# Gate values per block of 512 tokens, first transfers in order of need, expert weights rounded in four pieces

## The edit

The gate values are made block by block: a `tanh_b` (ScalarE) and a `gates` step (VectorE) per 512 tokens, and a shared chunk's output waits for those of its own block and, as before, for the last `rope`. VectorE clears the first half of `k_z` before its first step; GpSimd no longer clears the second half at the start but in a step `zero` after the last `rope`, and the zeros for the scatter area follow from it (`fill`). The transfers of the shared weights on ScalarE's queue wait until all of x has landed. The expert weights start after the last saved block; `low_e` is made in four pieces. The scatter steps no longer wait in the plan for the last `low_e`. The plan's costs and biases are new, and with them the order of all steps.

```diff
+E_PARTS = 4
-LANDS = {"load_e": 6000.0, "save_e": 6000.0, "raw_e": 3000.0}
-BIAS = {"ffn": 8000.0, "ffn_late": -400.0, "lead": 0.85, "score": 3000.0, "score_first": 400.0, "early": 0.0}
+LANDS = {"fill": 8000.0, "load_e": 6000.0, "save_e": 6000.0, "raw_e": 3000.0}
+BIAS = {"later": 1500, "shared": 0, "ffn": 2000, "ffn_late": 0, "lead": 0.8, "score": 1500, "score_first": 200, "early": 0}
...
+LATER = ("low_e", "scatter", "take_e", "zero")
+SHARES_PORT = ("stats", "norm", "rope")
...
         if kind == "scatter":
-            return [("route", 4), ("low_e", E - 1)]
+            return [("route", 4), ("fill",)]
...
         if kind == "raw_e":
-            return of("low_e", n - 1) + [("split_low", PIECES_GU + PIECES_DN - 1)]
+            return of("low_e", E_PARTS * n - 1) + [("split_low", PIECES_GU + PIECES_DN - 1), ("save", NB - 1, KINDS - 1)]
...
+        if kind == "zero":
+            return [("rope", NB - 1, KINDS - 1)]
...
-            return [("rest", c, tiles_of(c) - 1), ("route", 2)] + ([("save_y", c - 2)] if c - 2 >= SHARED else [])
+            return [("rest", c, tiles_of(c) - 1), *([("gates", c // 2), ("rope", NB - 1, KINDS - 1)] if c < SHARED else [])] + ([("save_y", c - 2)] if c - 2 >= SHARED else [])
...
+            if kind in SHARES_PORT:
+                ready = max(ready, clock["pool"])
...
+            if kind in LATER:
+                order += BIAS["later"]
...
+            act.wait_ge(s_x[NB - 1], 16)
             for n in range(LANDINGS):
                 act.dma_start(landed(n), piece_of(a["wgu"], a["wdn"], n)).then_inc(s_ws[n], 16)
...
+                if step[0] == "tanh_b":
+                    b = step[1]
+                    tiles = slice(TPB * b, TPB * (b + 1))
+                    after(act, s_logit, ("logit", b))
+                    nc.scalar.activation(gate[:, 0, tiles], lg[:, tiles, E], ACT.Tanh, scale=0.5).then_inc(s_tanh_b, 1)
...
                     if c < SHARED:
+                        after(act, s_gates, ("gates", c // 2))
                         if c == 0:
-                            after(act, s_route, ("route", 2))
                             after(act, s_rope, ("rope", NB - 1, KINDS - 1))
...
+            nc.vector.memset(k_z[:, 0, :, :].rearrange("p h t -> p (h t)").bitcast(F32), 0.0).then_inc(s_kz, 1)
             for step in steps:
```

More of the change, by code:

```diff
@@ L58 @@
 N_BLOCKS = len(BLOCKS)
-LAST_BLOCKS = [qb for g, qb in BLOCKS if g == KV_HEADS - 1]
+FIRST_OF = [min(b for b, (h, _) in enumerate(BLOCKS) if h == g) for g in range(KV_HEADS)]
+LAST_OF = [max(b for b, (h, _) in enumerate(BLOCKS) if h == g) for g in range(KV_HEADS)]
+COMPLETE = sorted((max(b for b, (_, q) in enumerate(BLOCKS) if q == qb), qb) for qb in range(NB))
+LAST_BLOCKS = [qb for _, qb in COMPLETE]
 FETCHES = [(TPB * qb + t, s) for qb in LAST_BLOCKS for t in range(TPB) for s in range(TOP)]
@@ L133, in length @@
     return ns
[L136 to L143, removed]
+COST = {"negate": 1000, "causal": 645, "turn_max": 230, "join": 530, "out": 500, "turn_out": 440, "divide": 640,
+        "gate": 4 * 118, "up": 4 * 118, "tanh": 300, "silu": 330, "hidden": 332, "high": 300, "low": 730,
+        "down": 3 * 118, "rest": 3 * 118, "chunk_out": 560, "stats": 2400, "root": 250, "norm": 1800, "xpose": 620,
+        "store_xt": 690, "rope": 1150, "evac": 590, "xround": 1000, "vstore": 560, "logit": 400, "route": 2700,
+        "tanh_b": 200, "gates": 100, "softmax": 300, "rank": 250, "split": 800, "split_low": 1800, "take_e": 1150,
+        "low_e": 2800 / E_PARTS + 60, "raw_e": 500, "raw_s": 1000, "save_e": 500, "zero": 3600, "fill": 1000, "ones": 1800,
+        "load_group": 480 * 2 * GROUP, "scatter": 980, "load_e": 1500, "load_x": 500, "turn_x": 225, "take_x": 500,
+        "save_y": 500, "fetch": 1000, "mix": 400, "load_xe": 500, "lift": 480, "lifted": 900, "project": 450,
+        "at": 480, "resid": 400, "final": 650, "store": 500}
+LATER = ("low_e", "scatter", "take_e", "zero")
+SHARES_PORT = ("stats", "norm", "rope")
 def plan():
@@ L166, in plan @@
         "vstore": ("dve", [("vstore", b) for b in tokens]), "logit": ("dve", [("logit", b) for b in tokens]),
+        "tanh_b": ("act", [("tanh_b", b) for b in tokens]), "gates": ("dve", [("gates", b) for b in tokens]),
         "rope": ("dve", [("rope", b, n) for b in tokens for n in range(KINDS)]),
@@ L175, in plan @@
         "raw_e": ("sp", [("raw_e", e) for e in range(E)]), "take_e": ("act", [("take_e", e) for e in range(E)]),
-        "low_e": ("pool", [("low_e", e) for e in range(E)]), "save_e": ("sp", [("save_e", e) for e in range(E)]),
-        "ones": ("sp", [("ones",)]),
+        "low_e": ("pool", [("low_e", e, n) for e in range(E) for n in range(E_PARTS)]), "save_e": ("sp", [("save_e", e) for e in range(E)]),
+        "zero": ("pool", [("zero",)]), "fill": ("sp", [("fill",)]), "ones": ("sp", [("ones",)]),
         "load_group": ("sp", [("load_group", g) for g in range(1, KV_HEADS)]),
@@ L205, in plan @@
     early_kinds = ("stats", "root", "norm", "xpose", "store_xt", "proj", "evac", "xround", "vstore", "logit", "rope",
-                   "save", "route", "softmax", "rank", "split", "split_low", "ones", "load_group", "scatter")
+                   "save", "route", "softmax", "rank", "split", "split_low", "fill", "ones", "load_group", "tanh_b", "gates")
     late_kinds = ("lift", "lifted", "project", "at", "resid", "final_dve", "final_pool")
@@ L209, in plan @@
     nth = {s: n for _, queue in streams.values() for n, s in enumerate(queue)}
-    clock = {"pe": 0.0, "dve": 0.0, "act": 0.0, "pool": 6000.0, "sp": 0.0}
+    clock = {"pe": 0.0, "dve": 0.0, "act": 0.0, "pool": 5500.0, "sp": 0.0}
     done = {}
@@ L244, in needs @@
             return [("proj", step[1], 2 * KINDS + 1)]
+        if kind == "tanh_b":
+            return [("logit", step[1]), ("root", 1)]
+        if kind == "gates":
+            return [("tanh_b", step[1])]
         if kind == "rope":
@@ L268, in needs @@
         if kind == "low_e":
-            return of("take_e", n)
+            return [("take_e", step[1])]
         if kind == "save_e":
-            return of("low_e", n)
+            return [("low_e", n, E_PARTS - 1)]
+        if kind == "zero":
+            return [("rope", NB - 1, KINDS - 1)]
+        if kind == "fill":
+            return [("zero",)]
         if kind == "ones":
-            return [("raw_e", E - 1)]
+            return [("fill",)]
         if kind == "load_group":
             g = step[1]
-            return [("ones",), *streams["save"][1]] if g == 1 else [("out", 4 * (g - 1) - 1)]
+            return [("ones",), *streams["save"][1]] if g == 1 else [("out", LAST_OF[g - HALF])]
         if kind == "turn_max":
@@ L281, in needs @@
             ready = [("load_group", g)] if g else [("save", b, m) for b in range(qb + 1) for m in range(2)]
+            ready += [("vstore", qb)]
             return of("turn_max", step[1] - AHEAD) + ready
@@ L302, in needs @@
             c = step[1]
-            return [("scatter", NT - 1, TOP - 1)] + ([("turn_x", c - 2)] if c - 2 >= SHARED else [])
+            return [("scatter", NT - 1, TOP - 1), ("low_e", E - 1, E_PARTS - 1)] + ([("turn_x", c - 2)] if c - 2 >= SHARED else [])
         if kind == "turn_x":
@@ L345, in needs @@
             mixed = [("mix", *FETCHES[TOP * TPB * (n + 1) - 1])]
-            return [("divide", 12 + n)] + ([("project", n - 1, 1)] if n else []) + mixed
+            return [("divide", COMPLETE[n][0])] + ([("project", n - 1, 1)] if n else []) + mixed
         if kind == "lifted":
@@ L373, in plan @@
                 ready = 7000.0
-            if kind == "split":
-                ready = 9000.0 + 500 * n
+            if kind == "split" and n < LANDINGS:
+                ready = 12000.0 + 1000 * n
             if kind in M_KINDS:
@@ L390, in plan @@
             order = start + ns - length(step)
+            if kind in ffn_kinds and step[1] < SHARED:
+                order -= BIAS["shared"]
             if kind in ffn_kinds:
@@ L564, in build @@
         s_zero, s_vone = sem("s_zero"), sem("s_vone")
+        s_kz, s_tanh_b, s_gates = sem("s_kz"), sem("s_tanh_b"), sem("s_gates")
         s_fill, s_ones = sem("s_fill"), [sem(f"s_ones{n}") for n in range(HALF)]
@@ L656, in _ @@
             sp.dma_start(ranks[:, :], a["ranks"]).then_inc(s_rank, 16)
-            sp.wait_ge(s_zero, 1)
+            sp.wait_ge(s_kz, 1)
             for h in range(GROUP):
@@ L660, in _ @@
                     .then_inc(s_ones[0], 16)
[L662 to L667, removed]
             for step in steps:
@@ L695, in _ @@
                     else:
-                        sp.wait_ge(s_low_e, e)
+                        sp.wait_ge(s_low_e, E_PARTS * e)
                     sp.dma_start(raw_e, a["wex"][e]).then_inc(s_raw_e, 16)
@@ L699, in _ @@
                     e = step[1]
-                    sp.wait_ge(s_low_e, e + 1)
+                    sp.wait_ge(s_low_e, E_PARTS * (e + 1))
```

(53 more changed lines are left out.)

## What the kernel has to compute

```python
xn = layernorm(x)                                  # 2048 tokens, HID 256
# attention: 16 heads, 4 key/value heads, D 16, causal, bfloat16
q, k, v = rope(xn @ Wq + bq), rope(xn @ Wk + bk), xn @ Wv + bv
p = softmax(where(causal, q @ k.T * D ** -0.5, min))
att = (p @ v) @ Wo
# feed-forward in float32: 8 experts of 176, two per token, and a shared expert of 704
top_w, top_i = top_k(softmax(xn @ gate_w.T), 2);  top_w /= sum(top_w)
moe = sum over the two of top_w * (silu(xn @ w_gate[e]) * (xn @ w_up[e])) @ w_down[e]
shared = (silu(xn @ sw_gate) * (xn @ sw_up)) @ sw_down * sigmoid(xn @ shared_gate_w)
out = x + att + moe + shared
```

## Baseline

| what | before |
|---|---|
| time, median of 3 | 696.95 us |
| the profiled execution's own time / its span | 698.64 us / 696.9 us |
| busy: PE, DVE, ACT, POOL | 598.0, 525.9, 453.3, 223.9 us |
| PE in the chain that ended last | 61% (DVE 20%, ACT 7%) |
| PE busy in 0 to 105 us | 57.0 us |
| PE busy in 210 to 550 us (clock 1.00) | 329.2 of 340 us |
| PE busy in 640 to 697 us (clock 0.75) | 36.4 us |
| last `rope` ends / gate values of all tokens done | 80.8 / 91.8 us |

### Profiler output for the unedited kernel

The page is one execution under the profiler, slowest core; times in us unless marked ns, Lnnn a source line. Parts: engine busy times, 40 slices in busy tenths (PEclk is TensorE's granted clock), DMA queues, the critical chain, the costliest instruction groups (busy, mean ns, idle before and its releaser), DMA issues.

```text
span 696.9 us, 11769 instructions
## 1 busy us (share of the span) xinstructions
PE 598.0 (86%) x3858; PEld 346.6 (50%) x3924; DVE 525.9 (75%) x1151; ACT 453.3 (65%) x966; POOL 223.9 (32%) x253
## 2 busy tenths in 40 slices
PE   0287759988999999999999999999999998988782
PEld 0273443441466666666665656655566553333331
DVE  6758878999678887888768787778777778997011
ACT  1365641640177868677787786777878677978881
POOL 8441333477321211311212123211212125762221
PEclk9999975995699999999999999999999999999885
DMA  9334765551100000010055543655533532322001
GB/s 320 155 98 118 252 213 170 161 196 51 53 1 3 1 0 2 8 32 8 14 178 188 175 149 120 169 175 182 186 106 110 169 103 71 105 68 62 22 24 60
DMA packets 33387, 74.53 MB, mean 107 GB/s; under 512 B 4896, under 2 KB 25120, under 8 KB 28976
## 3 DMA queue, kind: packets, MB, share of 16 engines
q1 hardware_dynamic: 29920, 65.79, 28.9%
q0 software_dynamic: 2560, 6.30, 3.0%
q10 hardware_dynamic: 848, 1.70, 0.7%
HBM read 48.74 MB, written 24.51 MB: 105 GB/s over the span
## 4 chain that ended last, share of the span: by engine, by line
PE 61%; DVE 20%; ACT 7%; issue 6%; DMA 2%; POOL 2%; SPq 1%; POOLq 0%; ACTq 0%; DVEq 0%
PE ps_m L1269 16%; PE ps_e L1289 15%; PE ps_gu L1337 11%; DVE mx L1097 10%; PE ps_d L1355 9%; PE ps_o L1303 4%; ACT prob L874 4%; PE ps_m L1272 2%; DMA x_t<-scr_y,place 1%; PE ps_m L1312 1%; DVE work L1141 1%; DVE x_in L985 1%; DVE y_all L1025 1%; DVE work L1149 1%; DVE mean_b L968 1%
## 5 line engine op out<-in xcount | busy, mean ns | idle before, releaser
L1097 DVE TENSOR_REDUCE mx<-ps_m 128x1 f32<-128x512 f32 (+3 forms) x640 | 364.8, 606 | 45.4 <-PE ps_m L1272 19.9
L874 ACT ACTIVATE prob<-ps_e 128x512 bf16<-128x512 f32 (+3 forms) x640 | 315.5, 536 | 94.6 <-PE ps_o L1303 63.0
L1269 PE MATMUL ps_m<-k_z,q_st 128*128 128x512 bf16 (+3 forms) x603 | 215.4, 372 | 24.5 <-DVE mx L1097 18.3
L1289 PE MATMUL ps_e<-qte,k_z 128*128 128x512 bf16 (+3 forms) x614 | 205.2, 357 | 14.9 <-ACT prob L874 11.1
L807 POOL TENSOR_TENSOR h_lo<-work,h_hi 128x256 fp32r<-128x256 f32 x94 | 68.3, 731 | 269.4 <-ACT h_hi L899 269.1
L1269 PEld LDWEIGHTS ps_m<-k_z,q_st 128*128 128x128 bf16 x640 | 61.1, 97 | 126.5 <-DVE mx L1097 107.6
L1289 PEld LDWEIGHTS ps_e<-qte,k_z 128*128 128x128 bf16 x640 | 60.7, 97 | 90.8 <-ACT prob L874 68.2
L1141 DVE SCALAR_TENSOR_TENSOR work<-work,ps_gu 128x256 f32<-128x256 f32 x94 | 39.1, 416 | 49.4 <-ACT work L892 48.9
L1337 PE MATMUL ps_gu<-x_r,ws_gu 128*128 128x256 f32 x384 | 71.2, 318 | 1.7 <-DVE work L1149 1.5
L801 POOL TENSOR_SCALAR_AFFINE_SELECT prob<-prob 128x512 bf16<-128x512 bf16 x64 | 41.1, 643 | 97.5 <-ACT prob L874 97.2
L892 ACT ACTIVATE work<-ps_gu 128x256 f32<-128x256 f32 x94 | 36.0, 384 | 48.9 <-PE ps_gu L1337 45.9
(11 more groups left out here) (132 smaller groups left out, 545.4 us busy)
## 6 DMA issues: line engine op xcount, KB each, us to landing
we<-scr_w SPq DMA_DIRECT2D x23, 1216.0 KB, 5.9
scr_w<-we SPq DMA_DIRECT2D x8, 1216.0 KB, 7.3
scr_y<-land SPq DMA_DIRECT2D x23, 256.0 KB, 6.1
land<-in_wex SPq DMA_DIRECT2D x8, 608.0 KB, 4.7
scr_s<-k_z SPq DMA_DIRECT2D x2, 1472.0 KB, 9.8
land<-scr_s SPq DMA_DIRECT2D x23, 128.0 KB, 2.1
x_in<-in_x SPq DMA_DIRECT2D x8, 256.0 KB, 3.9
out<-y_all SPq DMA_DIRECT2D x8, 256.0 KB, 2.1
```

Of the source, the lines that this page charges most:

```text
L874: nc.scalar.activation(prob[:, n % P_RING, off:], ps_e[:, n % E_BANKS, off:], ACT.Exp, scale=SCALE).then_inc(e_exp, 1)
L1097: nc.vector.tensor_reduce(mx[:, i % TPB, h, kb:kb + 1], ps_m[:, slot % M_BANKS, 0:width(i, kb)], AX.X, ALU.max).then_inc(m_free, 1)
L1269: mm = pe.matmul(bank, q_st[:, g % HALF, i * P:(i + 1) * P], k_z[:, g % HALF, h, kb * BLK:kb * BLK + w], start=True, stop=kb < qb)
L1289: mm = pe.matmul(ps_e[:, n % E_BANKS, off:], k_z[:, BLOCKS[b][0] % HALF, h, j * P:(j + 1) * P], qte[:, b % QTE_RING, off:], start=True, st ...
```

## Timing with the edit

Faster: a run takes 3.2% less time than it did.

The changed kernel takes 674.22 us (median of 4 runs, 674.02 to 674.48), beside 696.85 us for the kernel before in the same comparison: a ratio of 0.9682, with a 95% interval of 0.966 to 0.9705, or 22.6 us less. The profiled executions' spans are 671.8 us and 696.9 us. One part of the change stands in the diff alone: for the kinds in `LATER` the plan adds 1500 ns to the value by which it ranks its ready steps, so that other ready steps go ahead of scatters, expert weights and clearing.

A forecast was written before the change was run, and what follows sets the result against it. The prediction took TensorE to bound the kernel from 210 us on, so the gain had to come earlier: 5 us for the start, 4 for the gates, 10 for the scatters, 19 off 697, giving 678 us, range 662 to 694.

The forecast's parts named there:

- the start: Before the first projections: with GpSimd's memset moved and shared weights behind x, VectorE's chain gets 5 us shorter, perhaps 8.
- the gate values: First shared output waits for the last rotation (80.8 us), not the routing (91.8 us): feed-forward up to 11 us sooner, counted 4.
- the scatters: GpSimd's row, 134.82 to 175 us: spreading scatters and rounding pieces between low parts of hidden tiles recovers 10 us.
- a loss of 19.6 us of full-speed work: TensorE at 105 to 122 and 157 to 175 us: 15.4 us of busy time times clock in 35 us; half recovered.
- the clearing would cost little: After the last rotation: clearing and filling fall beside the scatter stage and cost little, coming before the second group.
- weaker biases: Last attention blocks run alone at half clock, filler used early: two 17 us stretches, about 706 us; chance of slower 0.09.

## Looking back

### Why the prediction was right, and which of its terms were wrong

The time was forecast at 678 us, in 662 to 694, and came out at 674.2 us. The sum was 5 us for the start, 4 us for the gate values and 10 us for the scatters, 19 us in all; measured were 22.6 us. The direction and the main place were right: the prediction looked for the gain in the first 210 us, where TensorE is poorly used. Up to 105 us, where the start and the gate values should have helped, TensorE did no more than before (54.7 us of full-speed work before, 55.0 us after); in 105 to 210 us it did 96.4 us and not 73.2 us. So the term for the scatters was half of what they gave, the start gave half of its term, and the gate values gave nothing.

**The main cause is the row of scatters on GpSimd.** Before the change all 32 stood in one row from 134.8 to 175 us. Behind it stood first two causal masks, which the second attention pass needs, and then the low parts of hidden tiles, which the feed-forward needs. So both stood still: no feed-forward matmul starts between 152.9 and 184.9 us, and ScalarE is idle from 152.0 to 184.3 us. TensorE does not wait for GpSimd in this time, only for VectorE, since the plan, which simulates the row, had put little but score matmuls there. With the spreading of the scatters put alone into the kernel before, it took 678.7 us against 698.0 us: 19.3 us, most of the gain. With the deferral taken out of the changed kernel, it took 686.9 us against 674.2 us, and the row was back, from 80 to 121 us, with TensorE at clock 0.50 in 105 to 122 us. That the two figures differ because the row stands elsewhere, and beside other work, in the two orders is argued and not shown. A long row need not do harm: in the changed kernel 15 scatters still stand together from 106.9 to 125.5 us, and TensorE, with other work ready, kept clock 1.00 there. That the expert weights held up ScalarE was the strongest rival: with only scatters and clearing deferred, the kernel took 674.0 us, so in the new order their place does not matter.

The prediction charged to the row a loss of 19.6 us of full-speed work in two half-clock stretches, 105 to 122 and 157 to 175 us, and halved it to 10 us, because VectorE is nearly full there and its maxima would only move. That step failed in three ways. First, the maxima did not move: with the scatters spread alone, VectorE took 27 of them in 157 to 175 us and 28 before, while TensorE did other work between them (108 matmuls and not 35), and the stretch was recovered whole, 17.4 us of full-speed work for 7.7 us. Second, the 35 us behind the row, at clock 0.82 before, were left out of the sum: VectorE had room there (26.1 of 35 us busy), and TensorE went from 27.1 to 34.5 us. Third, the stretch of 105 to 122 us was not the row's: the first scatter came at 134.8 us, and with the scatters spread alone this stretch kept clock 0.61 and gained 1.4 us. That half of the two stretches came out near what they gave together (9.7 and 1.4 us) is luck.

What keeps TensorE at half clock in 105 to 122 us of the kernel before stays open. Its list holds little but score matmuls there, and ScalarE waits 7.5 us for an expert weight and then 8.8 us for TensorE. In the changed kernel, whose whole order is new, the stretch is at clock 1.00.

Each scatter occupies GpSimd for 0.96 us and comes every 1.26 us. The Trainium skill ("DMA: Bandwidth & Descriptors", section "SWDGE vs HWDGE vs iDMA") says that for a transfer issued by GpSimd a core of that engine computes the descriptors; the busy time in this trace fits that, and no run here looks inside it.

**The start was forecast at 5 us and is worth some 2.5 us.** With the old start put back and the order kept, the kernel took 676.8 us, 2.5 us more; the intervals overlap, so even that is not clear of the noise. The mechanism was right at its beginning: the first transposes come at 14.9 us and not at 23.1 us, 8.2 us earlier where 5 us, perhaps 8, was forecast. What failed is the step from there to the end of the run. Against the old start in the same order the gain is 9.8 us at the first transposes, 4.8 us at the last rotation, and 3.1 us at the end of the routing's second part. In this last step the clearing, moved behind the last rotation, makes VectorE wait again: one operation on 4 columns takes 2.75 us beside GpSimd's memset and 0.16 us without it. The prediction said that the clearing would cost little there; it came with the loss of a third of what was left, since the routing's chain on VectorE begins at that very point. The Trainium skill ("SBUF — State Buffer", section "Who interferes with whom") says that VectorE in a two-port mode and GpSimd share a pair of ports, and that the one that issues first holds it for its whole instruction; the trace agrees, as the operation ends at 61.82 us and the memset at 61.79 us, though no run shows in which mode it ran. At the start of the kernel before, a cast waited longer than that: the memset that it met ended at 10.41 us, and the cast ended at 12.18 us, with the next memset (12.16 us).

**The gate values were forecast at 4 us and are worth nothing.** The prediction compared the last rotation (80.8 us) with the routing (91.8 us) in the old order. It expected feed-forward work for TensorE up to 11 us sooner. In the new order that work comes later: its first matmul starts at 57.5 us and not at 32.8 us. The first shared output begins only at 105.8 us, and the routing's second part is done at 69.2 us, so both waits are long over. With the old wait and undivided low parts put back in the same order the kernel took 673.1 us. The division into four does not spread anything either: the four pieces stand back to back for every expert. So two of the three parts that the title names carried nothing that can be measured; the spreading of the scatters, which it does not name, carried most.

**The biases act at the other end of the run.** The prediction feared that weaker biases would leave the last attention blocks alone, at 706 us. They did the opposite: 60 maxima are left behind the last routed write and not 75, and that stretch takes 110.3 us and not 118.1 us. With the old biases put back into the changed kernel it took 690.1 us, and 13.4 us of the 16.8 us between the two profiled spans lie behind the last routed write. Against the kernel with spread scatters alone, whose last routed write begins at 559.8 us, the whole change writes it 1.7 us later and then ends 7.6 us sooner after it: the biases move attention forward.

The parts do not add up (19.3 for the scatters alone, 12.7 for taking their spreading back, 15.9 for the biases, 22.6 in all), since each makes the plan order every step anew. A run that moves the scatters and keeps the order of all else was not made, so what the row does by itself is not parted from what the plan then did with the rest. What the new costs are worth by themselves, and the plan's rule that normalising and rotating wait for GpSimd (`SHARES_PORT`), was not tried either. Why the same 75 left maxima take 118 us in one order and 124 us in another stays open, so the number of maxima is not the whole cause of the shorter end.

### What to carry to other kernels

On an engine that works strictly in order, a long row of work that nobody waits for yet is as dear as what stands behind it: look for the stretch in which one engine does only such a row, another is idle and TensorE drops to half clock, and spread the row, or see that other work for TensorE is ready beside it. Check first that the row really stands in the stretch whose loss you charge to it. Do not discount such a loss because another engine looks full there: here VectorE kept its maxima, and TensorE worked between them. Before counting an early release, check in the new order when its taker comes: a wait that ends 36 us too early is worth nothing.

### What the runs showed of the hardware

A VectorE operation on 4 columns waited through more than one GpSimd instruction: the cast of the old start began at 7.08 us, during a memset that ended at 10.41 us, and ended at 12.18 us, with the next memset, which ended at 12.16 us. TensorE stood at the lower of its two clock levels (0.50, 1.2 of 2.4 GHz) in 157 to 175 us of the kernel before, busy 15.38 of 18 us with 35 score matmuls and waiting 2.7 us in all for VectorE between them. It stood at 1.00 when second-pass and feed-forward matmuls filled the same stretch (17.36 of 18 us, 108 matmuls). Filling 2.7 us of waits went with 9.7 us more of full-speed work.
